# Expert gating spread over the attention before it, token rows scattered to expert regions, pairs gathered at the end

### What is the reference?

```python
h = _L0_tok_ref(x, L0_tok_Wp, L0_tok_b)                      # patches @ Wp.T + b + position
h = _layernorm(h + _L0_attn_ref(h, ...))                     # 16 heads of 16, rotary, causal
h = _layernorm(h + _L0_ffn_ref(h, ...))                      # int8-quantised MLP 256-1024-256
h = _layernorm(h + _L1_attn_ref(h, ...))                     # 16 heads of 64, attention across heads
h = _layernorm(h + _L1_ffn_ref(h, Wg, W1, b1, Wo, bo))
# _L1_ffn_ref, with E = 8 experts and 2 of them for each token:
gate_scores = softmax(einsum('btd,ed->bte', x, Wg))
topk_val, topk_idx = top_k(gate_scores, 2)
topk_val = topk_val / (topk_val.sum(-1, keepdims=True) + 1e-9)
comb = (one_hot(topk_idx, E) * topk_val[..., None]).sum(-2)
for e in range(E):
    a, b = split(einsum('btd,hd->bth', x, W1[e]) + b1[e], 2)  # 512 columns each
    out = out + (einsum('bth,dh->btd', a * sigmoid(b), Wo) + bo) * comb[..., e:e+1]
```

### Which lines change?

- The gating runs in nine batches (seven of 4 tiles, two of 2). A batch has eight stages of small operations, one stage at the end of each unit of the attention (two stages per unit in its last two rounds); the ninth batch runs at the start of the expert tiles' block. Eleven small matmuls per batch of four count the places.
- Each expert owns a region of 4097 rows in a new DRAM tensor `slot_rows`, written with zeros (33.6 MB in 16 DMAs from ScalarE's queue) during the first attention. As a batch is placed, GpSimd scatters the token rows straight to these regions, two scatters per tile; `h_rows` and its 32 stores are gone.
- The gating block is gone, with its one-hot matrices. A short tile table (owner of each tile, source row of each slot) is computed in the expert tiles' block. The weights are loaded in that block too, one expert after another, and TensorE and ScalarE wait for the expert at hand.
- An expert tile's result is stored in slot order by a plain DMA from ScalarE's queue, and `combine` gathers each token tile's pairs with two indirect DMAs on GpSimd. The root of the variance moves from GpSimd to ScalarE (Sqrt) and VectorE (reciprocal).

```diff
+SLOT_TILES = 2 * TOKENS // P + EXPERTS
+REGION = TOKENS + 1
+BATCHES = tuple((4 * b, 4) for b in range(TILES // 4 - 1)) + ((TILES - 4, 2), (TILES - 2, 2))
+M_LAST = TOKENS // (2 * P) + 1
...
+def gate_step(nc, dve, G, b, stage):       # link(): add 1 to a semaphore and wait for it
+    if stage == 0:
+        link(nc.vector.tensor_reduce(mx, logit, AX.X, ALU.max))
+        nc.vector.tensor_tensor(d, logit, over_e(mx), ALU.subtract).then_inc(s["g_d"], 1)
+    elif stage == 1:
+        dve.wait_ge(s["g_exp"], b + 1)
+        link(nc.vector.tensor_reduce(se, p, AX.X, ALU.add))
+        link(nc.vector.reciprocal(se, se))
+        link(nc.vector.tensor_tensor(p, p, over_e(se), ALU.mult))
...
+    elif stage == 7:
+        dve.wait_ge(s["g_placed"], b + 1)
+        link(nc.vector.tensor_tensor(pos, G["ps"][:, 0:n * EXPERTS].rearrange("p (t e) -> p t e", e=EXPERTS),
+                                     over_t(base), ALU.add))
+        link(nc.vector.tensor_tensor(G["used"][:, :], G["ps"][:, 4 * EXPERTS:5 * EXPERTS], base[:, :], ALU.add))
+        for ch, oh in ((0, oh0), (1, oh1)):
+            link(nc.vector.tensor_tensor(sel, oh, pos, ALU.mult))
+            link(nc.vector.tensor_reduce(G["slotf"][:, ch, t0:t0 + n], sel, AX.X, ALU.add))
+        nc.vector.tensor_copy(G["slot"][:, :, t0:t0 + n], G["slotf"][:, :, t0:t0 + n]).then_inc(s["g_slot"], 1)
+def gate_place(nc, pe, G, b):
+    nc.tensor.matmul(before, G["lower"][:, :], a[:, 0:n, :].rearrange("p t e -> p (t e)"), start=True, stop=False,
+                     skip_group_check=True)
+    for t in range(n - 1):
+        for later in range(t + 1, n):
+            nc.tensor.matmul(before[:, later * EXPERTS:(later + 1) * EXPERTS], G["ones"][:, :], a[:, t, :],
+                             start=False, stop=t == n - 2, skip_group_check=True)
+    for t in range(n):
+        ins = nc.tensor.matmul(total, G["ones"][:, :], a[:, t, :], start=t == 0, stop=t == n - 1,
+                               skip_group_check=True)
+def gate_scatter(nc, pool, G, b, i):
+    wait_apart(pool, G["s"]["g_slot"], b + 1)
+    nc.gpsimd.indirect_dma_start(G["x_rows"], bass.IndirectOffsetOnAxis(ap=G["slot"][:, ch, t:t + 1], axis=0),
+                                 G["h"][:, t, :], None).then_inc(G["s"]["x_out"], 16)
 ... cross_head_attention, VectorE, end of each unit
+                        for b, stage in gate_slots(m, u):
+                            gate_step(nc, dve, S["gate"], b, stage)
 ... slot_tiles
+                for e in range(EXPERTS):                                        # SyncE
+                    for half, x in ((0, G["w_hi"]), (1, G["w_lo"])):
+                        sp.dma_start(x[:, e, :], S["w_parts"][half, e]).then_inc(w_in[e], 16)
+                    sp.dma_start(G["bias"][:, e, :], G["be"][:, e * 2 * FF:(e + 1) * 2 * FF]).then_inc(w_in[e], 16)
-                    if i >= BACK:                                               # GpSimd
-                        scatter(i - BACK)
+                for b in (last - 1, last):
+                    for i in range(2 * BATCHES[b][1]):
+                        gate_scatter(nc, pool, gate, b, i)
+                pool.wait_ge(gate["s"]["x_out"], 16 * 2 * TILES)
+                pool.wait_ge(s["t_source"], 1)
+                for i in range(N):
+                    gather(i)
+                    if on(i - 1, N):                                            # ScalarE
+                        store(i - 1, (place - 1) % 4)
+                for stage in (0, 1, 2, 3, 4, 5, 7):                             # VectorE
+                    gate_step(nc, dve, gate, last, stage)
...
+                tt(belongs[:, :, :], end[:, :].unsqueeze(1).to_broadcast([P, N, EXPERTS]),
+                   S["count"][:, :].unsqueeze(2).to_broadcast([P, N, EXPERTS]), ALU.is_le)
...
+                    pe.wait_ge(s["m_w_in"], e + 1)                      # TensorE, and ScalarE's seed
 ... combine
-                        sp.dma_start(pair_g[place][:, :, :], rows[:, bass.ds(t, 1), :, :].rearrange(
-                            "p a ch f -> p (a ch) f")).then_inc(s[f"c_g_in{place}"], 16)
+                    for ch in range(2):                                         # GpSimd
+                        wait_apart(pool, s["c_mixed"], t - 3)
+                        nc.gpsimd.indirect_dma_start(pair_g[t % 4][:, ch, :], None, G["g_rows"],
+                                                     bass.IndirectOffsetOnAxis(ap=G["row"][:, ch, t:t + 1], axis=0)
+                                                     ).then_inc(s[f"c_g_in{t % 4}"], 16)
```

More of the change, by code:

```diff
@@ L123, in build @@
         if upto >= 3:
[L125 to L130, removed]
+            S.update(wg=sb("wg", [P, DC * EXPERTS]),
+                     slot_no=sb("slot_no", [P, SLOT_TILES]), count=sb("count", [P, SLOT_TILES]),
+                     lower_f=sb("lower_f", [P, P]))
+            gate = S["gate"] = gate_buffers(S)
+            S["gate_consts"] = [(S["lower_f"], "lower"), (S["count"], "count"), (S["slot_no"], "slot_no"),
+                                (gate["first"], "first_slot"), (gate["rank"], "rank")]
             cross_head_attention(nc, A, S)
@@ L941, in _, with gate_buffers @@
                     down(2 * pair + 1, 1)
+def gate_buffers(S):
+    sb = S["sb"]
+    G = {n: sb("g_" + n, [P, 4, EXPERTS]) for n in ("d", "p", "pm", "sel", "pos")}
+    G["oh"] = [sb(f"g_oh{ch}", [P, TILES, EXPERTS]) for ch in range(2)]
+    G.update({n: sb("g_" + n, [P, 4]) for n in ("mx", "se", "cm", "v0", "v1")})
+    G.update(logit=sb("logit", [P, TILES, EXPERTS]), rank=sb("rank", [P, EXPERTS]),
+             first=sb("first_slot", [P, EXPERTS]), used=sb("used", [P, EXPERTS]),
+             assigned=sb("assigned", [P, 4, EXPERTS], BF16), slotf=sb("slotf", [P, 2, TILES]),
+             slot=sb("slot", [P, 2, TILES], U32), share=[sb(f"share{ch}", [P, TILES]) for ch in range(2)],
+             lower=sb("lower", [P, P], BF16), ones=sb("ones", [P, P], BF16),
+             ps=S["ps"]("ps_gate", [P, 5 * EXPERTS]), x_rows=S["x_rows"], h=S["h"], links=[0])
+    G["s"] = {n: S["sem"](n) for n in ("g_logit_in", "g_link", "g_d", "g_exp", "g_assigned", "g_placed", "g_slot",
+                                       "g_used", "g_consts", "x_out")}
+    return G
@@ new lines, in gate_step, with link, over_e, over_t @@
+def gate_step(nc, dve, G, b, stage):
+    t0, n = BATCHES[b]
+    s = G["s"]
+    d, p, pm, sel, pos = (G[x][:, 0:n, :] for x in ("d", "p", "pm", "sel", "pos"))
+    oh0, oh1 = (G["oh"][ch][:, t0:t0 + n, :] for ch in range(2))
+    mx, se, cm, v0, v1 = (G[x][:, 0:n] for x in ("mx", "se", "cm", "v0", "v1"))
+    def link(ins):
+        G["links"][0] += 1
+        ins.then_inc(s["g_link"], 1)
+        dve.wait_ge(s["g_link"], G["links"][0])
+    def over_e(x):
+        return x.unsqueeze(2).to_broadcast([P, n, EXPERTS])
+    def over_t(x):
+        return x[:, :].unsqueeze(1).to_broadcast([P, n, EXPERTS])
+    def highest(x, v):
+        link(nc.vector.tensor_reduce(v, x, AX.X, ALU.max))
+        link(nc.vector.tensor_tensor(sel, x, over_e(v), ALU.is_equal))
+        link(nc.vector.tensor_tensor(sel, sel, over_t(G["rank"]), ALU.mult))
+    def one_hot(oh):
+        link(nc.vector.tensor_reduce(cm, sel, AX.X, ALU.max))
+        link(nc.vector.tensor_tensor(oh, sel, over_e(cm), ALU.is_equal))
+    if stage == 0:
+        dve.wait_ge(s["g_logit_in"], t0 + n)
+        if b == 0:
+            dve.wait_ge(s["g_consts"], 16 * 5)
+        logit = G["logit"][:, t0:t0 + n, :]
+        link(nc.vector.tensor_reduce(mx, logit, AX.X, ALU.max))
[5 more added lines that the diff above has]
+        link(nc.vector.tensor_tensor(p, p, over_e(se), ALU.mult))
+    elif stage == 2:
+        highest(p, v0)
+    elif stage == 3:
+        one_hot(oh0)
+        link(nc.vector.scalar_tensor_tensor(pm, oh0, -4.0, p, ALU.mult, ALU.add))
+    elif stage == 4:
+        highest(pm, v1)
+    elif stage == 5:
+        one_hot(oh1)
+        nc.vector.tensor_tensor(G["assigned"][:, 0:n, :], oh0, oh1, ALU.add).then_inc(s["g_assigned"], 1)
+    elif stage == 6:
+        link(nc.vector.tensor_tensor(se, v0, v1, ALU.add))
+        link(nc.vector.tensor_scalar(se, se, 1e-9, None, ALU.add))
+        link(nc.vector.reciprocal(se, se))
+        for ch, v in ((0, v0), (1, v1)):
+            link(nc.vector.tensor_tensor(G["share"][ch][:, t0:t0 + n], v, se, ALU.mult))
+    elif stage == 7:
+        base = G["first"] if b == 0 else G["used"]
+        dve.wait_ge(s["g_placed"], b + 1)
[6 more added lines that the diff above has]
+        nc.vector.tensor_copy(G["slot"][:, :, t0:t0 + n], G["slotf"][:, :, t0:t0 + n]).then_inc(s["g_slot"], 1)
@@ new lines, in gate_scatter, with gate_slots @@
+def gate_scatter(nc, pool, G, b, i):
+    t0, n = BATCHES[b]
+    t, ch = t0 + i // 2, i % 2
+    wait_apart(pool, G["s"]["g_slot"], b + 1)
+    nc.gpsimd.indirect_dma_start(G["x_rows"], bass.IndirectOffsetOnAxis(ap=G["slot"][:, ch, t:t + 1], axis=0),
```

(131 more changed lines are left out.)

312 lines of the change are left out of this document (80 added, 232 removed).

### What does the profiler show before the change?

How to read it: one execution, slowest core, us unless ns; L and a number is a source line. 1 busy time by engine, 2 the same in 40 slices (tenths; PEclk the granted TensorE clock), 3 DMA queues, 4 the chain that set the end, 5 groups by cost and what they waited for, 6 DMA issues and landing times. The chain is left out here.

```text
span 1488.4 us, 38465 instructions
## 1 busy us (share of the span) xinstructions
PE 1264.4 (85%) x13834; PEld 920.9 (62%) x13889; DVE 1028.9 (69%) x2122; ACT 781.4 (53%) x1486; POOL 492.9 (33%) x610
## 2 busy tenths in 40 slices
PE   5799999995866577999999999999851799999698
PEld 3577777774333356888878788888630344444376
DVE  4888888886888655777777777777649344444377
ACT  3355555553965444555555555555520465656365
POOL 2233333330735401122121221212114366666233
PEclk9899999997975599999999999999965799999899
DMA  7020200000000265433334444343327133333585
GB/s 305 2 87 2 87 2 2 2 2 1 0 0 0 104 141 143 115 94 94 97 94 106 109 108 109 97 121 94 97 74 318 65 131 134 131 134 129 175 248 182
DMA packets 176273, 146.48 MB, mean 98 GB/s; under 512 B 139904, under 2 KB 149248, under 8 KB 174976
## 3 DMA queue, kind: packets, MB, share of 16 engines
q1 hardware_dynamic: 165904, 115.15, 26.5%
q0 software_dynamic: 9216, 28.32, 5.6%
q10 hardware_dynamic: 1008, 0.98, 0.2%
HBM read 91.47 MB, written 52.95 MB: 97 GB/s over the span
## 5 line engine op out<-in xcount | busy, mean ns | idle before, releaser
L1242 POOL TENSOR_TENSOR normed<-probs,inv 128x512 f32<-128x512 f32 x64 | 66.7, 1042 | 430.6 <-DVE inv L1326 430.6
L1341 DVE TENSOR_TENSOR oT_lo<-ps_o,oT_hi 64x256 bf16<-64x256 f32 x256 | 108.0, 422 | 98.0 <-ACT oT_hi L1207 95.4
L85 PE MATMUL ps_p<-h1T_hi,wqkv_hi 128*128 128x256 bf16 x512 | 142.2, 278 | 7.7 <-DVE h1T_lo L1271 6.2
L86 PE MATMUL ps_p<-h1T_lo,wqkv_hi 128*128 128x256 bf16 x512 | 141.2, 276 | 0.0
L87 PE MATMUL ps_p<-h1T_hi,wqkv_lo 128*128 128x256 bf16 x512 | 141.1, 276 | 0.0
L1801 ACT COPY ps_eu<-bias_e 128x1024 f32 x72 | 73.1, 1017 | 90.2 <-DVE g L1838 81.0
L1162 ACT COPY qkv<-ps_p 64x512 f32<-64x512 f32 x128 | 73.5, 575 | 88.8 <-PE ps_p L87 88.1
L1877 PE MATMUL ps_eu<-we_hi,xT_hi 128*128 x288 | 110.3, 383 | 7.3 <-issue 3.5
L1207 ACT CAST oT_hi<-ps_o 64x256 bf16<-64x256 f32 x256 | 93.7, 366 | 38.9 <-PE ps_o L1465 36.6
L1877 PE MATMUL ps_eu<-we_hi,xT_lo 128*128 x286 | 109.2, 382 | 0.8
L1877 PE MATMUL ps_eu<-we_lo,xT_hi 128*128 x272 | 104.0, 382 | 0.0
(11 more groups left out here) (288 smaller groups left out, 3750.1 us busy)
## 6 DMA issues: line engine op xcount, KB each, us to landing
value_rows<-v_tok SPq DMA_DIRECT2D x128, 128.0 KB, 2.5
v_in<-value_rows SPq DMA_DIRECT2D x32, 512.0 KB, 4.1
pair_g<-gated_rows SPq DMA_DIRECT2D x32, 512.0 KB, 4.6
patches<-patches_in SPq DMA_DIRECT2D x3, 3072.0 KB, 10.4
ew_f<-we_in SPq DMA_DIRECT2D x16, 512.0 KB, 4.6
expert_weights<-ew_hi SPq DMA_DIRECT2D x17, 256.0 KB, 2.0
expert_weights<-ew_lo SPq DMA_DIRECT2D x17, 256.0 KB, 2.4
qkv<-fold_in SPq DMA_DIRECT2D x2, 2048.0 KB, 18.1
```

The source lines that it names most:

```text
L85: nc.tensor.matmul(out, sh, mh, start=first and k == 0, stop=False)
L86: nc.tensor.matmul(out, sh, ml, start=False, stop=False)
L1341: ins = nc.vector.tensor_tensor(lo[q, pp], src[64 * pp:64 * pp + 64, ip], hi[q, pp], ALU.subtract)
```

### What were the times without the change?

| what | before |
|---|---|
| median of 3 runs | 1490.09 us (1489.91 to 1492.01) |
| profiled execution | 1490.34 us, span 1488.4 us |
| TensorE busy | 1264.4 us (85%) |
| VectorE busy | 1028.9 us (69%) |
| ScalarE busy | 781.4 us (53%) |
| GpSimd busy | 492.9 us (33%) |
| chain that ended last | 2% the DMA of the last output, all else at 1% or less |

### What was expected?

A 57.7 us serial chain from first gating operation to first expert product, TensorE nearly idle, set the end; TensorE bound the work around it. Saving 36 us and giving back 22, 1490 - 36 + 22 = 1476 us, range 1456 to 1496.

### Faster or slower?

Change in run time: +1.3%.

The changed kernel takes 1510.38 us, the median of 4 runs (1509.06 to 1511.38); the kernel before, timed beside it, 1490.42 us (1489.91 to 1492.01). The ratio is 1.013, with a 95% interval of 1.0114 to 1.0146: it is slower by 20 us. The forecast was 1476 us, within 1456 to 1496.

A forecast was written before the change was run, and what follows sets the result against it.

The forecast's parts named there:

- Most of VectorE's operations fit into its waits, and I charge 4 us.: Steady attention rounds: three to seven VectorE operations per unit (0.6 to 1.5 us) mostly fit its 1.3 us waits for ScalarE; 4 us.
- Eleven matmuls per batch cost 1.1 us, 8 us in all.: Attention, on a full TensorE: eleven matmuls per batch, each with a 0.10 us weight load, add 8 us in all.
- The last two rounds cost 7 us.: Last two attention rounds: two stages per unit meet a latency-bound stretch, TensorE busy 14.35 of 20 us; charged 7 us.
- The new start of the expert block takes 22 us for the old 57.7.: Before the first expert product: last batch 6 us, scatters 5, landing, gather and transposes 6, weight traffic 5; saves about 36.
- The tile table: Start of the expert block: some 8 us of VectorE work on the table hides beside the scatters.
- Clearing the regions lies beside idle DMA engines.: Writing zeros to the experts' regions runs while DMA engines are idle; no time was charged for it.
- Weight waits in the tiles and the pair gathers cost 3 us together.: Expert tiles and last block: waits for an expert's weights and two GpSimd gathers per tile (2.5 us per tile) cost 3 us.
- The other side that the forecast named: Attention: VectorE's small chains delay next scores half a microsecond in some 60 units, 30 us, giving 1504 us; slower had 0.17.

### Why was the prediction wrong?

The main cause: the gating's small VectorE operations were put at the end of each attention unit, ahead of the row maxima, the shift and the projection copy that the next unit waits for. With the operations in that place rounds 4 to 15 of the attention took 426.2 us, with the very same operations moved to VectorE's idle time in the middle of the unit 407.7 us, and before the change 406.0 us. That move alone turned 1510.4 us into 1491.7 us, the time of the kernel before (ratio 1.0006, 0.9996 to 1.0016). With the attention's row scatters on GpSimd left out in its place the rounds still took 426.1 us. It did not make the kernel faster than before, because the last rounds, the start of the expert block, the fill of the zeros and the expert tiles also took more than forecast. The Trainium skill, PSUM — Partial Sum Buffer, Engine vs sequencer instructions, calls the queues of ScalarE, VectorE and GpSimd strict FIFO. By that rule all that stands behind an operation in its queue is held up by it, however much idle time lies further down, and these runs agree.

Step by step:

- **"Most of VectorE's operations fit into its waits, and I charge 4 us."** This step failed most: put at 4 us, these operations and their exponentials cost 19.3 us in rounds 4 to 15: with both left out these rounds took 406.9 us and not 426.2. The waits were there (1.3 us per unit ahead of `oT_lo`), but the operations stood elsewhere in the queue, so they delayed TensorE's next work and left the waits nearly as they were (10.4 us in eight units before, 9.4 after). Charged with the matmuls were 12 us for the steady rounds, which grew by 20.1. The miss looks smaller in that sum only because the matmuls were put far too high. Of the 20.1 us, 7.5 came through ScalarE, which waited 2.36 us per batch at the unit's end for the input of its exponential: with that exponential one unit later the kernel took 1503.8 us.
- **"Eleven matmuls per batch cost 1.1 us, 8 us in all."** Too dear. The eleven together are 0.42 us busy in the trace, and their weight loads of 0.10 us each overlap, 0.42 us in all. With VectorE's small operations left out and the matmuls kept, the rounds were only 0.8 us longer in sum than before the change. The Trainium skill, TensorE: Matmul & The Clock Gate, Wait — 56ns, not 53.3ns?, gives about 25 ns as the floor from one small matmul's start to the next. The trace agrees: the eleven start 25 to 28 ns apart.
- **"The last two rounds cost 7 us."** The other attention rounds, mostly the 16th, grew by 4.2 us and the stretch behind the last unit by 10.4, 14.6 in all. I had not counted that the block can't end before its scatters: with the attention's scatters left out the stretch was 24.4 us, not 31.5. The small operations weigh here too: with them left out the 16th round took 21.4 us, not 28.7.
- **"The new start of the expert block takes 22 us for the old 57.7."** It took 32.1, so 25.6 us were saved, not 36. Missed was a wait on SyncE, which issued all 26 weight loads before it signalled the first. With the signal given as each expert lands, the start took 24.5 us and the kernel 1502.7 us, in one run. In that trace the last batch and its scatters took 11.2 us, as forecast (11), though eight scatters stood there and not four; landing, first gather and first transposes, put at 6 us with 5 more for the weights' traffic, took 13.3. The tile table did hide beside the scatters: in the changed kernel it was ready at 1163.74 us, and the first gather waited for the last scatter until 1166.97.
- **"Clearing the regions lies beside idle DMA engines."** The transfers did: from the fifth tile's split to the attention's first unit, the stretch in which they run, 503.1 us passed before the change and 501.8 after it. But the fill of their source, 3.52 us on GpSimd, stood in its queue ahead of that split, and the section up to the first unit grew by 4.5 us. With the fill at the start of the queue the first unit came 3.6 us sooner, though the last one only 0.5 us sooner.
- **"Weight waits in the tiles and the pair gathers cost 3 us together."** The expert tiles grew by 5.6 us and the last block by 0.7, twice the charge. In the timeline ScalarE's bias copy starts 0.88 to 0.89 us behind the start of VectorE's product `g` that it waits for, where it was 0.81, in each of 72 tiles. That would make 5.8 us and fits the added wait on a register's value; that wait was not tried alone, so this cause is not shown.

The other side that the forecast named, VectorE's chains delaying every unit by half a microsecond more, was the mechanism that came true: 20.1 us over 48 units are 0.42 us per unit. Its time, 1504 us, does not come out of its own terms, as 1476 and 30 are 1506; that the measured 1510 is near it is in part luck, for the 30 us were not reached, and the expert block's start and the fill, on which it says nothing, added theirs. It was taken for the unlikely case, because idle time was summed over a unit and not looked for at the place where the operations were to stand.

### What carries over to other kernels?

Before work is put into another stage's idle time, find where in the engine's own queue that idle time lies, and put it directly ahead of that wait; an engine that idles a fifth of the time, as VectorE did here, can still be the one that delays. A consumer of the moved work on another engine (here the exponential) belongs far enough down its queue that its input is there when its turn comes, or it stops everything behind it. When a block of loads is shared by several users, signal the first user's data before the last load is issued.

### What did the runs show of the hardware?

- An indirect scatter of 128 rows of 1 KB landed 2.4 us after the start of its issue at the attention's end, 1.4 us after the issue's end. With the expert weights loading beside it (DMA engines busy 98% of the time) the eight scatters took 5.8 us in the median, and the last one 5.5.
- The next block started 4.9 us after the end of the last scatter's issue, 3.5 us after its landing, and 0.3 us after the last VectorE operation where the attention had no scatters. What those 3.5 us are is not shown.
- The plain store of an expert tile's result took 2.0 us from issue to landing.
- SyncE's issue of a load took 0.32 to 0.65 us for the first twelve loads and, but for one of 0.43, 1.05 to 3.21 us for those behind them, so an instruction behind 26 loads came 26 us after the first. With at most six loads under way, in the run with the signal given as each expert lands, no issue took more than 0.54 us.
- Eleven matmuls of 8 or 32 columns in bf16, each with its own 128x128 weight load of 0.10 us, started 25 to 28 ns apart at a granted clock of 1.00.
- GpSimd's fill of 128x4097 float32 took 3.52 us.
